# Norm and attention steps moved along the feed-forward stream of a macaron layer on eight cores

**Profile.** How to read it: one execution, slowest core, us unless ns; L and a number is a source line. 1 busy time by engine, 2 the same in 40 slices (tenths; PEclk the granted TensorE clock), 3 DMA queues, 4 the chain that set the end, 5 groups by cost and what they waited for, 6 DMA issues and landing times.

```text
span 4867.1 us, 84724 instructions; the slowest of 8 cores (4841.6 to 4867.1 us)
## 1 busy us (share of the span) xinstructions
PE 4305.1 (88%) x35238; PEld 3666.1 (75%) x35238; DVE 2659.0 (55%) x3547; ACT 1022.3 (21%) x1602; POOL 2.3 (0%) x17
## 2 busy tenths in 40 slices
PE   0096999899999989999999999999999999999979
PEld 0074878788787878878787888878787887878868
DVE  7636465555546555554655555465555546555553
ACT  2121122212112221211222121122212112221211
POOL 0000000000000000000000000000000000000000
PEclk9986999999999999999999999999999999999999
DMA  7300000000000000000000000000000000000000
GB/s 240 105 1 9 1 1 27 1 27 1 27 1 1 27 1 27 1 27 1 1 27 1 27 1 27 1 1 27 1 27 1 27 1 1 27 1 18 1 10 10
DMA packets 64413, 93.51 MB, mean 19 GB/s; under 512 B 1056, under 2 KB 50208, under 8 KB 64032
## 3 DMA queue, kind: packets, MB, share of 16 engines
q1 hardware_dynamic: 64032, 88.08, 5.7%
HBM read 71.30 MB, written 16.78 MB: 18 GB/s over the span
## 4 chain that ended last, share of the span: by engine, by line
PE 66%; DVE 17%; issue 7%; ACT 7%; DMA 1%; SPq 1%; DVEq 1%; ACTq 0%
PE bank L862 19%; PE bank L863 19%; PE bank L846 8%; PE bank L847 8%; PE bank L915 5%; PE bank L886 4%; DVE g_l L333 4%; ACT g L702 3%; DVE g_h L331 2%; DVE sq L301 2%; ACT g L723 2%; DVE sq L303 1%; PE bank L815 1%; DVE sq L583 1%; SPq L179 1%
## 5 line engine op out<-in xcount | busy, mean ns | idle before, releaser
L846 PE MATMUL bank<-xn_h,w8u 128*128 128x256 bf16 x8192 | 1855.3, 278 | 104.9 <-ACT g L723 92.8
L847 PE MATMUL bank<-xn_l,w8u 128*128 128x256 bf16 x8192 | 1854.4, 278 | 0.0
L862 PE MATMUL bank<-g_h,w8d 128*128 128x256 bf16 x8192 | 1833.1, 276 | 0.0
L863 PE MATMUL bank<-g_l,w8d 128*128 128x256 bf16 x8192 | 1831.8, 276 | 0.0
L846 PEld LDWEIGHTS bank<-xn_h,w8u 128*128 128x128 fp8e4 x8192 | 819.1, 100 | 220.3 <-issue 111.4
L847 PEld LDWEIGHTS bank<-xn_l,w8u 128*128 128x128 fp8e4 x8192 | 815.7, 100 | 118.1 <-issue 0.6
L863 PEld LDWEIGHTS bank<-g_l,w8d 128*128 128x128 fp8e4 x8192 | 811.3, 99 | 121.8 <-issue 13.8
L862 PEld LDWEIGHTS bank<-g_h,w8d 128*128 128x128 fp8e4 x8192 | 811.8, 99 | 110.6 <-issue 7.2
L340 DVE TENSOR_TENSOR acc<-acc,g 128x512 f32<-128x512 f32 x480 | 332.5, 693 | 435.9 <-ACT g L702 435.9
L702 ACT ACTIVATE g<-g 128x512 f32<-128x512 f32 x512 | 322.3, 630 | 1171.4 <-DVE g_l L333 1171.4
L356 DVE TENSOR_TENSOR bank<-bank,sS 128x512 f32<-128x512 f32 x128 | 89.6, 700 | 833.5 <-PE bank L863 831.6
(11 more groups left out here) (153 smaller groups left out, 2139.2 us busy)
## 6 DMA issues: line engine op xcount, KB each, us to landing
stage<-wupT SPq DMA_DIRECT2D x8, 2048.0 KB, 25.3
stage<-wdnT SPq DMA_DIRECT2D x8, 2048.0 KB, 10.5
cb<-xT SPq DMA_DIRECT2D x16, 1024.0 KB, 8.3
X<-xT SPq DMA_DIRECT2D x16, 1024.0 KB, 5.5
out<-X SPq DMA_DIRECT2D x16, 1024.0 KB, 4.5
gsT<-guidT SPq DMA_DIRECT2D x1, 2048.0 KB, 16.2
gd<-guid SPq DMA_DIRECT2D x1, 2048.0 KB, 21.3
```

The lines of the kernel that those rows point to most:

```text
L846: e.matmul(out, w, xn_h[:, t * B:(t + 1) * B], start=(t == 0), stop=False)
L847: inst = e.matmul(out, w, xn_l[:, t * B:(t + 1) * B], start=False, stop=(t == DT - 1))
L862: e.matmul(out, w, g_h[:, ft, :], start=(ft == 0), stop=False)
L863: inst = e.matmul(out, w, g_l[:, ft, :], start=False, stop=(ft == FT - 1))
```

**Old kernel.**

| what | value |
|---|---|
| time, median of 3 runs (lowest, highest) | 4849.23 us (4848.84, 4853.98) |
| the profiled execution: its time | 4868.64 us |
| its span on the slowest core (core 5) | 4867.1 us |
| spans of the 8 cores | 4841.6 to 4867.1 us |
| mean granted TensorE clock, 8 cores | 0.967 to 0.973 |
| TensorE matmul busy | 4305.1 us (88%) |
| TensorE weight loads busy (they overlap the matmuls) | 3666.1 us (75%) |
| VectorE busy | 2659.0 us (55%) |
| ScalarE busy | 1022.3 us (21%) |
| DMA, mean | 19 GB/s |

**Task.**

```python
def ternary_linear(x, w):
    alpha = mean(abs(w))
    w_q = sign(w) * (abs(w) > 0.5 * alpha)
    return (x / (rms(x) + 1e-8)) @ w_q.T

def ffn(x):                                   # 1024 -> 4096 -> 1024
    return ternary_linear(gelu(ternary_linear(x, w_up)), w_down)

def attn(x):                                  # window of the 8 last steps
    diffs = x[1:] - x[:-1]
    mag = norm(window of diffs)
    normed = window of diffs / mag
    combined = pos_weights * tanh(2 * mag)
    sims = cosine(normed, guidance)           # 512 guidance rows
    influence = softmax(2 * sims) @ guidance
    return sum((0.6 * normed + 0.4 * influence) * combined) / sum(combined)

x = x + 0.5 * ffn(layernorm(x))
x = x + attn(layernorm(x))
x = x + 0.5 * ffn(layernorm(x))
```

**Patch.** In the first stream (the pairs and quarters of the first feed-forward), the influence products go to three PSUM banks in place of one; norm 1's mean tree, centring and variance tree stand earlier in VectorE's program, norm 1 uses the row buffer `ln` as scratch instead of `sq`, and its mean product stands after quarter 0 instead of quarter 1; norm 2's mean tree stands one pair later and its product after the last pair. In the second stream, the centred square, the variance tree and the root stand one pair later, the attention rows are split in two, one pair apart, and the square of the steps, their tree and the magnitude products stand later, the products behind quarter 0. ScalarE takes the root of the feed-forward before the magnitude roots, and VectorE the column steps after the eviction of quarter 0.

```diff
@@ -115,6 +115,8 @@
 
     bank = [nc.alloc_psum_tensor(f"bank{i}", [128, 512], F32).ap() for i in range(8)]
     M, O, ST, SIM, IB = bank[0:2], bank[2:4], bank[4], bank[5:7], bank[7]
+    INF = [IB, SIM[0], SIM[1], IB]
+    FIRST = 29
 
     def sem(name):
         return nc.alloc_semaphore(name)
@@ -294,15 +296,13 @@
             ternary(g, stage[g], w8d[:, 4 * g:4 * g + 4, :], s_td)
 
 
-        def tree(src, done, n, free):
-
-            for s, v in free:
-                wait(e, s, v)
-            e.tensor_add(sq[:, 0:4 * B], src[:, 0:4 * B], src[:, 4 * B:8 * B]).then_inc(done, 1)
+        def tree(dst, src, done, n):
+
+            e.tensor_add(dst[:, 0:4 * B], src[:, 0:4 * B], src[:, 4 * B:8 * B]).then_inc(done, 1)
             e.wait_ge(done, n + 1)
-            e.tensor_add(sq[:, 0:2 * B], sq[:, 0:2 * B], sq[:, 2 * B:4 * B]).then_inc(done, 1)
+            e.tensor_add(dst[:, 0:2 * B], dst[:, 0:2 * B], dst[:, 2 * B:4 * B]).then_inc(done, 1)
             e.wait_ge(done, n + 2)
-            e.tensor_add(sq[:, 0:B], sq[:, 0:B], sq[:, B:2 * B]).then_inc(done, 1)
+            e.tensor_add(dst[:, 0:B], dst[:, 0:B], dst[:, B:2 * B]).then_inc(done, 1)
 
         def to_rows(f, c, scale, s_scale, v):
 
@@ -361,8 +361,12 @@
 
         def n1_mean(b):
             e.wait_ge(s_cb, 16 * (b + 1))
-            free = [(s_v2, b - 1)] if b >= 2 else [(s_v1, b)]
-            tree(cb, s_t1, 3 * b, free)
+            if b >= 2:
+                e.wait_ge(s_u, 8 * (b - 1))
+            if b == 2:
+                e.wait_ge(s_ie, FIRST)
+            wait(e, s_v1, b)
+            tree(lnf, cb, s_t1, 3 * b)
 
         def n1_centre(b):
             e.wait_ge(s_m1, b + 1)
...
@@ -398,21 +402,25 @@
 
         def na_mean(b):
             e.wait_ge(s_x, 4 * f1(b) + 4)
-            tree(X[b % 2], s_ta, 3 * b, [(s_v1, min(b + 2, NB))])
+            wait(e, s_v2, b)
+            tree(sq, X[b % 2], s_ta, 3 * b)
 
         def na_centre(b):
             e.wait_ge(s_ma, b + 1)
+            e.wait_ge(s_v1, min(b + 2, NB))
             e.tensor_sub(ln[:, :, 1:B + 1], tiles(X[b % 2], DT), wide(ST[:, 0:B], DT)).then_inc(s_ca, 1)
 
         def na_var(b):
             e.wait_ge(s_qa, b + 1)
-            tree(sq, s_ua, 3 * b, [])
+            tree(sq, sq, s_ua, 3 * b)
 
         def na_rows(b):
             e.wait_ge(s_ra, b + 1)
             e.reciprocal(sB, sB).then_inc(s_aa, 1)
             e.wait_ge(s_aa, b + 1)
             e.tensor_mul(ln[:, :, 1:B + 1], ln[:, :, 1:B + 1], wide(sB, DT)).then_inc(s_ln, 1)
+
+        def na_steps(b):
             e.wait_ge(s_ln, b + 1)
 
             before = lnc.unsqueeze(2) if b else ln[:, :, 1:2]
...
@@ -580,7 +587,7 @@
                 e.wait_ge(s_u, 8 * b + 8)
                 e.wait_ge(s_iw, iw_done(b))
                 e.wait_ge(s_ie, FIRST)
-            e.tensor_add(sq[:, sl], IB, sq[:, sl]).then_inc(s_ie, 1)
+            e.tensor_add(sq[:, sl], INF[q], sq[:, sl]).then_inc(s_ie, 1)
             e.wait_ge(s_ie, n + 1)
             e.tensor_mul(tiles(sq[:, sl], 2), tiles(sq[:, sl], 2), wide(iw, 2)).then_inc(s_ie, 1)
             e.wait_ge(s_ie, n + 2)
@@ -617,11 +624,14 @@
                         q_carry(i)
                     if p in (5, 7, 9, 11):
                         at_out(i, (p - 5) // 2)
-                    if p == 12:
+                    if p == 13:
                         n2_mean(i)
 
             if i >= 0:
                 n2_centre(i)
+            if n1:
+                n1_mean(i + 2)
+            if i >= 0:
                 n2_var(i)
             if nx:
                 b = i + 1
@@ -629,18 +639,15 @@
                 res = (s_res[b % 2], 16 * (b // 2 + 1))
                 ffn_out(f, 0, X[b % 2], res)
             if n1:
-                n1_mean(i + 2)
+                n1_centre(i + 2)
             if i >= 0:
                 n2_rows(i)
             if nx:
                 ffn_out(f, 1, X[b % 2], None)
             if n1:
-                n1_centre(i + 2)
+                n1_var(i + 2)
             if nx:
                 ffn_out(f, 2, X[b % 2], None)
-            if n1:
-                n1_var(i + 2)
-            if nx:
                 ffn_out(f, 3, X[b % 2], None)
 
             f = f2(i)
@@ -652,21 +659,22 @@
                         na_mean(i + 1)
                     if p == 3:
                         na_centre(i + 1)
-                    if p == 5:
+                    if p == 6:
                         na_var(i + 1)
-                    if p == 9:
+                    if p == 10:
                         na_rows(i + 1)
-                    if p == 12:
+                    if p == 11:
+                        na_steps(i + 1)
+                    if p == 14:
                         na_mag(i + 1)
 
             if n1:
                 n1_rows(i + 2)
-            if nx:
-                at_columns(i + 1)
             if i >= 0:
                 ffn_scale(f)
                 ffn_out(f, 0, X[i % 2], None)
             if nx:
+                at_columns(i + 1)
                 at_alpha(i + 1)
                 at_weighted(i + 1)
                 at_max(i + 1, 0)
...
@@ -770,17 +778,19 @@
                     ffn_pair(f, p)
                 if nx:
                     b = i + 1
-                    if p == 4:
+                    if p == 5:
                         e.wait_ge(s_ca, b + 1)
                         e.activation(tiles(sq, DT), ln[:, :, 1:B + 1], AF.Square).then_inc(s_qa, 1)
-                    if p == 8:
+                    if p == 9:
                         e.wait_ge(s_va, b + 1)
                         wait(e, s_a2, 2 * b)
                         e.activation(sB, ST[:, 0:B], AF.Sqrt, bias=eps5).then_inc(s_ra, 1)
-                    if p == 11:
+                    if p == 13:
                         e.wait_ge(s_dl, b + 1)
                         square(sq, dl, s_dq)
 
+            if i >= 0:
+                ffn_root(f)
             if nx:
                 b = i + 1
                 e.wait_ge(s_mag, b + 1)
@@ -788,9 +798,6 @@
                 e.activation(mg, ST[:, 0:B], AF.Sqrt, bias=tiny, scale=float(D)).then_inc(s_mr, 1)
                 wait(e, s_nb, 2 * b)
                 e.activation(cols["mgc"], ST[:, B:B + 2], AF.Sqrt, bias=tiny, scale=float(D)).then_inc(s_mr, 1)
-            if i >= 0:
-                ffn_root(f)
-            if nx:
                 e.wait_ge(s_mr, 2 * b + 2)
                 if b:
                     e.wait_ge(s_iw, iw_kept(b))
@@ -824,14 +831,16 @@
         def n1_mean(b):
             e.wait_ge(s_t1, 3 * b + 3)
             if b >= 2:
-                e.wait_ge(s_qe, 2 * b - 2)
+                e.wait_ge(s_ie, FIRST + 8 * (b - 2) + 3)
             else:
                 wait(e, s_r1, 2 * b)
-            spread((SIM[0] if b >= 2 else ST)[:, 0:B], sq[:, 0:B], s_m1)
+            spread((SIM[0] if b >= 2 else ST)[:, 0:B], lnf[:, 0:B], s_m1)
 
         def n1_var(b):
             e.wait_ge(s_u1, 3 * b + 3)
-            spread((SIM[1] if b >= 2 else ST)[:, 0:B], sq[:, 0:B], s_v1)
+            if b >= 2:
+                e.wait_ge(s_ie, FIRST + 8 * (b - 2) + 5)
+            spread((SIM[1] if b >= 2 else ST)[:, 0:B], lnf[:, 0:B], s_v1)
 
         def ffn_pair(f, p):
             k = 16 * f + p
@@ -865,19 +874,18 @@
                     e.wait_ge(s_acc, 16 * f + 16)
                     if f:
                         e.wait_ge(s_rt, f)
-                        if f >= 3:
-                            e.wait_ge(s_ie, FIRST_IE + 8 * (f // 2 - 1))
+                    if f % 2:
+                        e.wait_ge(s_ie, FIRST + 8 * (f // 2) + 7)
                     e.matmul(IB[:, 0:B], ones, acc[:, 0:B], start=True, stop=False)
                     e.matmul(IB[:, 0:B], ones, acc[:, B:2 * B], start=False, stop=True).then_inc(s_ssq, 1)
             inst.then_inc(s_mm2, 1)
-
-        FIRST_IE = 29
 
         def sims(b, k):
             e.wait_ge(s_dl, b + 1)
             if b == 0:
                 e.wait_ge(s_gs, 1)
-            wait(e, s_qe, 2 * b)
+            if b:
+                e.wait_ge(s_ie, FIRST + 8 * (b - 1) + 5)
             if b + 1 < NB:
                 if b >= 1:
                     e.wait_ge(s_c1, b + 2)
@@ -903,16 +911,13 @@
             if q == 0:
                 e.wait_ge(s_qf, 3 * b + 3)
                 e.wait_ge(s_guid, 16)
-                e.wait_ge(s_rt, min(2 * b + 1, 2 * NB))
-                wait(e, s_rt, f1(b) + 1)
-                if b >= 1:
-                    e.wait_ge(s_rt, f2(b - 1) + 1)
-            else:
-                e.wait_ge(s_ie, FIRST_IE + 8 * b + 2 * q - 1)
+                e.wait_ge(s_rt, 2 * b + 1)
+            if q == 3:
+                e.wait_ge(s_ie, FIRST + 8 * b + 1)
             for h in range(2):
                 t = 2 * q + h
                 for gt in range(GT):
-                    inst = e.matmul(IB[:, h * B:(h + 1) * B], gd[:, gt, t * 128:(t + 1) * 128], QT[:, gt, :],
+                    inst = e.matmul(INF[q][:, h * B:(h + 1) * B], gd[:, gt, t * 128:(t + 1) * 128], QT[:, gt, :],
```

(44 more changed lines are left out.)

**After the run.** Faster: a run takes 4.2% less time than it did.

The change makes the kernel faster: 4646.4 and 4646.8 us against 4849.23 us, a ratio of 0.9579 (95% interval 0.9551 to 0.9607), so 203 us or 4.2% less. In the profiled execution of the changed kernel cores 0 to 3 ran at a disturbed clock (0.86), so cores 4 to 7 (4634.4 to 4645.0 us, granted clock 0.983 to 0.985) are read, and of the experiments only undisturbed executions are compared.

What follows compares the result with a forecast made beforehand. TensorE, streaming the two feed-forward products of each block, was taken to bound the kernel. Gains of 80 + 48 + 60 + 15 = 203 us were to bring 4849 to about 4645 us, range 4575 to 4720.

Steps and rivals of the forecast that it cites:

- The norm 1 variance: First down-projection: tree ahead of quarter 2's eviction removes a 4.2 us wait and slower matmuls, 14 x 5.7 = 80 us.
- about 1.5 us lost: Behind the norm 1 variance wait: matmuls at 0.42 instead of 0.27 us for some 3 us.
- The influence products: First stream: three of four wait about 1 us for one PSUM bank; three banks save 48 us.
- The second stream: Second feed-forward with attention norm: splitting rows and moving magnitudes behind quarter 0 gains 60 us, perhaps 15 us of clock.
- some 6 us earlier: Second stream: how much sooner the pairs end with rows split and magnitudes behind quarter 0.
- Net 4 us in 15 blocks, 60 us, and perhaps 15 us of clock: Second stream: pairs end some 6 us earlier, less about 2 us of waiting in quarter 0.
- The way to end slower: GELU chain's waits reappear in quarter 0, norm 2's variance is pushed: 15 us a block against 14, about 4865 us; chance 0.03.

Runs made afterwards that it cites:

- that execution: Changed kernel with only the last of the three additions of norm 1's variance tree put back behind the eviction of quarter 2: 4699.5 us.

**Why the prediction was right, and where its terms were not.**

The forecast was 4645 us, the measured time 4646.4 to 4646.8 us. The three parts of the gain were named rightly, and so was the way each comes about, but that the sum came out within 2 us is luck: one term was some 20 us too small, one 7 us, and one 40 us too large.

**The norm 1 variance, forecast 80 us, measured some 100 us.** This is the main cause, half of the whole gain. Before, the additions that make norm 1's variance (its tree) stood on VectorE behind the scaling of quarter 2, the third of the four parts of the down-projection, which can't begin before that quarter's last product; TensorE, with nothing else in its program, idled 4.2 us between two quarters in each of 14 blocks. With only that tree moved ahead in the old kernel the time was 4749.4 to 4750.6 us (ratio 0.9776, 0.9744 to 0.9808), 99 us less; with only that tree put back in the new kernel it was 4749.3 and 4754.5 us, 103 and 108 us more. The mechanism was right, and the mis-sized term is the clock. The forecast added "about 1.5 us lost" to each wait for slower matmuls behind it, from one block in which they stayed slow for some 3 us; in a block of core 4 it was 5 us. With the tree put back the stage took 6.7 us more a block, 93.9 us in 14 blocks: 60.4 us of waits and 33.5 us, 2.4 a block, of slower matmuls, at a granted clock of 0.94 or 0.97 in place of 1.00. The other 9 to 14 us of that run lie outside this stage, part of them in the start. The Trainium skill (Perfetto Trace Analysis, Matmul Optimizations) says that the matmul engine scales its power with its use, so that matmuls should run back to back; this stage agrees, with 0.94 or 0.97 where there was the wait and 1.00 where there was none.

**The influence products, forecast 48 us, measured 55 us.** Three of a block's four products waited 1 us each until VectorE had read the one bank. With the one bank taken back in the new kernel, 48.1 us of waits returned and the time rose by 55 us, to 4700.9 and 4701.9 us. TensorE bounds that stretch, so each microsecond of wait was at least one of time; in one block, 2.9 us of idle time came with 0.7 us of longer busy time, whose cause stays open. The Trainium skill (Perfetto Trace Analysis, Matmuls) advises rotating independent groups of matmuls through different PSUM banks so that the reading of one overlaps the next; the 48.1 us agree.

**The second stream, forecast 60 us and 15 us of clock, measured 31 us.** Three things were right: the chain of GELU, split and norm steps is not made shorter; the pairs would end "some 6 us earlier" (5.7 us by one block of each trace: the down-projection began 59.0 us after the start of the stream's first GELU step and 64.7 us before); and quarter 0, the first part of the down-projection, would then wait 2 us (0.9 and 1.1 us measured). The step that failed is the balance, "Net 4 us in 15 blocks, 60 us, and perhaps 15 us of clock". It set only the 2 us of waits against the 6 us. But part of the earlier end is no gain: the magnitude products left the pairs and run behind quarter 0, where they take 0.8 us still. The two stages together got 2.4 us shorter in the same blocks, and the stage of the pairs 2.2 us a block on average (1102.2 to 1069.1 us over 15); some 0.5 us of the difference is not assigned. With the whole second stream put back in the new kernel the time was 29 to 34 us longer, and the waits alone came to 30.1 us.

The clock did rise in this stage, from 0.95 in twelve of the 15 blocks to 0.95 in five and 0.98 to 1.00 in ten (core 4); in the block looked at, a wait of 2.1 us late in the pairs was still followed by some 3 us of matmuls of 0.42 us each. The higher clock gave next to no time: before, the stage took 72.85 us at 0.95 and at 0.98 alike; after, 70.8 to 71.2 us at 0.98 and at 1.00 alike, and 71.6 to 71.9 us at 0.95.

The forecast also put weight on dividing the attention rows, because of 92.8 us of waits for GELU. One of these 16 waits, 19.5 us, was in the start, so the second stream had 73 us. With the rows whole again in the new kernel, the waits for GELU were 93.1 us against 58.4 us, and the time only 4 us longer, because 29.8 us of waits at quarter 0 went away with that. The waits were real, but TensorE met the same chain again at the end of quarter 0, where the sum of squares is needed; a wait that only moves is no gain.

**The way to end slower.** The forecast had feared that all of the chain's waits would reappear in quarter 0, at 15 us a block, together with a delay of norm 2's variance by the norm 1 trees that now stand ahead of it. The waits did reappear in quarter 0, but as 29.8 us over the whole kernel, 2 us a block, and norm 2's variance was not delayed: the first down-projection shows no idle time at all after the change.

**What to carry to other kernels.**

On an engine that runs its program in order, a short reduction placed behind an eviction inherits the end of the product that the eviction waits for; if its own input is ready, move it ahead. Here that one swap gave 100 us of 4849. Price a wait between dense matmuls with the slower matmuls behind it, over the whole stage and over many blocks (busy time and granted clock), not from one wait's row: here 2.4 us came on top of 4.3. And before counting a wait as gain, follow the chain that causes it to the next place where the waiting engine needs its end: dividing the rows took away 35 us of waits, 30 us of them came back at quarter 0, and 4 us of time were left.

**What the runs showed of the hardware.**

A wait of 2.19 us before the same product was followed by a lower clock in the first five blocks of core 4 (the stage took 55.8 to 56.0 us) and not in the other nine (54.1 us); in those the clock fell in the stage that followed, and three stages together took 192.5 us in an early block and 192.3 us in a later one. Other cores of that execution fell in other blocks, core 1 in one and core 7 in twelve. Waits of 1 us in the first stream left the clock at 1.00. With waits of 4.3 us it was 0.94 in the stage in six blocks and 0.97 in eight; in a block with 0.94 the matmuls took 0.42 us each, at the lower of the clock's two levels (1.2 of 2.4 GHz), for about 5 us before they were back at 0.27 us.
